# Order of attention groups and of q/k preparation in the rounds of a fused two-layer kernel

## What was changed

A mixed round now runs the four windowed groups of batch b first and then all four causal groups of batch b-1. Near its end it fetches the input of the next round (`fetch(1)`), or takes the rows of h for the last round, and prepares and copies the first pair of groups of the next round, so that the next round (`ready=True`) starts with groups 0 and 1 whose q and k are in their buffers. Which of the three qk buffers a group has is now a table (`QK_OF`). The first mixed round is not `ready`: it fetches its own input and prepares its first pair. The exponential of the key features now goes into `u.o` in place of the rotation's product buffers, which puts `v1_sum` behind `k_feat`. The three mixed rounds are written out, without the loop. The core of the diff:

```diff
@@ -44,6 +44,8 @@
 KS = SLOTS * HD
 KM = KS + 3
 RING = 3
+QK_OF = {4: (0, 1, 2, 1, 0, 1), 8: (0, 1, 2, 0, 1, 2, 0, 2, 0, 1), 0: ()}
 CELLS = 3
 WQ = P + WINDOW
 E_, F_, TOPK = 8, 1024, 2
...
@@ -219,14 +221,18 @@
                 "x2_turn": "x2_take", "k1": "k1_sum", "v1": "v1_sum", "q1": "q_feat", "kv": "kv_mask", "m": "m_take",
                 "a": "a_take", "out1": "y3", "h_turn": "h_take"}
-    def __init__(self, windowed, fetched, route):
-        self.windowed, self.fetched = windowed, fetched
+    def __init__(self, windowed, ready, fetched, coming, route):
         self.groups = len(windowed)
+        self.windowed = windowed + (() if coming is None else (coming, coming))
+        self.ready, self.fetched, self.coming = ready, fetched, coming
+        self.first = 1 if ready else 0
         self.units = [(g, h) for g in range(self.groups) for h in range(2)]
-        self.of_kind = {True: [g for g in range(self.groups) if windowed[g]],
-                        False: [g for g in range(self.groups) if not windowed[g]]}
+        self.of_kind = {w: [g for g in range(self.groups) if windowed[g] == w] for w in (True, False)}
+        self.qk_of = QK_OF[self.groups]
         self.begin()
         if route:
             self.describe_route()
...
@@ -285,18 +296,24 @@
         turned, i = [], 0
         self.cells = [(g, h, t) for g, h in units for t, a, e in self.query_cells(g, h)]
-        fetched = self.fetched and (("refill", 1, NC - 1),) or ()
-        if fetched:
-            add(("source",), "SP", 6.0)
+        first, coming = self.first, self.coming
+        def fetch(late):
+            add(("source", late), "SP", 6.0, ("h_turn", 1, NC - 1) if late else None)
             for y in range(2):
                 for c in range(NC):
-                    add(("fetch", y, c), "PE", 0.45, ("source",))
-                    add(("refill", y, c), "ACT", 0.6, ("fetch", y, c))
+                    add(("fetch", late, y, c), "PE", 0.45, ("source", late), ("out1", 3) if late else None)
+                    add(("refill", late, y, c), "ACT", 0.6, ("fetch", late, y, c))
         def prep(j):
+            of_rows = []
+            if j == groups // 2:
+                of_rows = [("refill", 1, 1, NC - 1) if coming else ("h_take", 1, NC - 1)]
+            elif windowed[2 * j] and self.fetched:
+                of_rows = [("refill", 0, 1, NC - 1)]
             for t in range(NT):
                 n = NT * j + t
-                add(("proj", j, t), "PE", 0.66, *(fetched if windowed[2 * j] else ()),
+                add(("proj", j, t), "PE", 0.66, *of_rows,
                     name("load", 2 * j - 1, 1, 5, None) if t == 0 else None,
                     name("values", 2 * j - 3, 1, NT - 1) if j >= 2 else None)
                 add(("rotate", j, t), "DVE", 0.69, ("proj", j, t), name("add", *divmod(n - 2, NT)) if n >= 2 else None)
...
@@ -318,7 +335,7 @@
                     load(g)
         def load(g, y=None):
-            last = ("power",) + self.last_piece(g - RING, 1) if g >= RING else None
+            last = ("power",) + self.last_piece(self.behind(g), 1) if self.behind(g) is not None else None
             q = 3 if y is None else 2 * y + 1
             for part, kind in enumerate(("high", "mid", "low")):
                 for a in range(2):
...
@@ -378,7 +399,9 @@
                     unit(n, h)
                 if n:
                     softmax(n - 1, h)
-            if n in (2, 4) and n + 2 < groups:
+            if n and n % 2 == 0 and n // 2 + 1 < pairs:
+                if n // 2 + 1 == groups // 2 and coming:
+                    fetch(1)
                 prep(n // 2 + 1)
     def describe_norm(self, name, after, applied):
...
@@ -468,11 +491,10 @@
             for k in (2 * h, 2 * h + 1):
                 add(("k1", k), "PE", 1.75, ("x2_take", h, 1), ("r", 3), ("v0", 3))
                 add(("k1_sum", k), "DVE", 0.7, ("k1", k), ("r", 3), ("v0", 3))
-                add(("k1_exp", k), "ACT", 0.55, ("k1_sum", k), ("k_feat", k - 2) if k >= 2 else None,
-                    ("add", self.groups // 2 - 1, NT - 1))
+                add(("k1_exp", k), "ACT", 0.55, ("k1_sum", k))
                 add(("k_feat", k), "DVE", 0.6, ("k1_exp", k))
                 add(("v1", k), "PE", 1.75, ("x2_take", h, 1))
-                add(("v1_sum", k), "DVE", 0.7, ("v1", k))
+                add(("v1_sum", k), "DVE", 0.7, ("v1", k), ("k_feat", k))
         for h in range(2):
             for c in range(NC):
                 add(("q1", h, c), "PE", 1.75, ("k1", 2 * h + 1), ("v1", 2 * h + 1))
...
@@ -623,22 +646,24 @@
             for x in plan.program["SP"]:
                 kind = x[0]
                 if kind == "source":
-                    sp.dma_start(u.src[:, :, :], next_x.rearrange("o (t p) d -> p (o t) d", p=P)).then_inc(s.src_in, 16)
+                    if x[1]:
+                        done(sp, "h_turn", 1, NC - 1)
+                    sp.dma_start(u.src[:, :, :], (coming_x if x[1] else own_x).rearrange("o (t p) d -> p (o t) d", p=P)).then_inc(s.src_in, 16)
                 elif kind == "load":
                     _, g, a, slot, y = x
                     part = [slot in slots for slots in SLOTS_OF[a]].index(True)
-                    sp.wait_ge((s.high_done, s.mid_done, s.low_done)[part], 4 * (g // 2) + (4 if y is None else 2 * y + 2))
-                    if g >= RING:
-                        sp.wait_ge(s.exp_done, order[("power",) + plan.last_piece(g - RING, 1)] + 1)
+                    sp.wait_ge((s.high_done, s.mid_done, s.low_done)[part], 4 * (g // 2 - plan.first) + (4 if y is None else 2 * y + 2))
+                    if plan.behind(g) is not None:
+                        sp.wait_ge(s.exp_done, order[("power",) + plan.last_piece(plan.behind(g), 1)] + 1)
                     cols = slice(0, T) if y is None else slice(BANK * y, BANK * y + BANK)
-                    sp.dma_start(u.qk[g % RING][HD * slot:HD * slot + HD, HG * a:HG * a + HG, cols],
+                    sp.dma_start(u.qk[plan.qk_of[g]][HD * slot:HD * slot + HD, HG * a:HG * a + HG, cols],
                                  u.split[HG * HD * (g % 2):HG * HD * (g % 2 + 1), a, part, cols]
-                                 ).then_inc(loaded[g if g else groups + y], 16)
+                                 ).then_inc(loaded[g if g else 2 * NG + 2 + y], 16)
                 elif kind == "spread":
                     _, g, h = x
                     n = unit_number(g, h)
                     sp.wait_ge(s.rows_read, n + 1)
-                    sp.dma_start(u.qk[g % RING][KS:KS + 3, 0:HG, BANK * h:BANK * h + BANK], u.mrow[n % 2][0:3 * HG, :]
+                    sp.dma_start(u.qk[plan.qk_of[g]][KS:KS + 3, 0:HG, BANK * h:BANK * h + BANK], u.mrow[n % 2][0:3 * HG, :]
                                  ).then_inc(rows_sent[n % 2], 16)
                 elif kind == "x3_in":
                     sp.dma_start(u.o[:, :, :], x4_dram[bass.ds(route * T, T), :].rearrange("(t p) d -> p t d", p=P)
...
@@ -984,8 +1011,10 @@
                     act.activation(xa[:, 0, BANK * y:BANK * y + BANK], u.psum[:, plan.bank[("back",) + x[1:]], :], ACT.Copy
                                    ).then_inc(s.back_read, 1)
                 elif kind == "refill":
-                    _, y, c = x
+                    _, late, y, c = x
                     act.wait_ge(s.turned_back, n + 1)
+                    if late:
+                        done(act, "out1", 3)
                     act.activation(xa[:, c, BANK * y:BANK * y + BANK], u.psum[:, plan.bank[("fetch",) + x[1:]], :], ACT.Copy
                                    ).then_inc(s.fetched, 1)
...
@@ -1808,18 +1837,22 @@
             later = ctx.enter_context(nc.semaphore("later_weights_in"))
             set_up(nc, ctx, made, a, slots_dram, z_dram, x4_dram, later)
             u = named(made)
-            near, far = (True,) * NG, (False,) * (NG // 2)
-            def attend(windowed, ahead=None, route=None, later=None):
-                next_x = a["x"][bass.ds(ahead, 1), :, :] if ahead is not None and later is None else None
-                attend_and_pass_on(nc, u, rounds, windowed, ahead, next_x, route, later, slots_gathered, slots_dram, z_dram, x4_dram)
+            near, far = (True,) * NG, (False,) * NG
+            def rows_of(batch):
+                return a["x"][bass.ds(batch, 1), :, :]
+            def attend(windowed, **which):
+                attend_and_pass_on(nc, u, rounds, windowed, slots_gathered=slots_gathered, slots_dram=slots_dram, z_dram=z_dram,
+                                   x4_dram=x4_dram, **which)
                 clear(nc, rounds)
-            attend(near, 0, later=later)
-            attend(far + near + far, 1)
-            with nc.Fori(1, B - 1) as b:
-                attend(far + near + far, b + 1, b - 1)
-            attend(far + far, None, B - 2)
-            attend((), None, B - 1)
+            attend(near, ahead=0, later=later)
+            for b in range(1, B):
+                more = b < B - 1
```

(62 more changed lines are left out.)

## What the kernel has to compute

```python
# layer 0: attention with a window, then a gated mix
q, k, v = heads(x @ w_qkv.T); q, k = rotary(q), rotary(k)
allowed = (j <= i) & (i - j < 64)
x1 = norm(x + softmax(where(allowed, q @ k.T * scale, -inf)) @ v @ w_out.T)
x2 = norm(x1 + sigmoid(xr @ W_r) * (relu(xk @ W_k) ** 2 @ W_v))   # xr, xk: mixes of x1 and x1 one token earlier
# layer 1: linear attention, then a block with causal attention and experts
x3 = norm(x2 + linear_attention(x2))
h  = norm(x3, g, b)
x4 = x3 + causal_softmax_attention(h @ Wqkv) @ Wproj              # all earlier keys
z  = norm(x4, g, b); top 2 of 8 experts by z @ Wgate, capacity 1024
out = norm(x4 + gate * expert(z))
```

## The kernel as it stood

| | us |
|---|---|
| median of three runs (lowest, highest) | 2194.8 (2194.42, 2198.81) |
| the profiled execution's own time | 2197.95 |
| its span | 2196.2 |

### Profiler output for the unedited kernel

The page is one execution under the profiler, slowest core; times in us unless marked ns, Lnnn a source line. Parts: engine busy times, 40 slices in busy tenths (PEclk is TensorE's granted clock), DMA queues, the critical chain, the costliest instruction groups (busy, mean ns, idle before and its releaser), DMA issues. The chain is left out here.

```text
span 2196.2 us, 33587 instructions
## 1 busy us (share of the span) xinstructions
PE 1874.8 (85%) x11092; PEld 1115.5 (51%) x11092; DVE 1030.1 (47%) x2379; ACT 900.9 (41%) x1855; POOL 684.8 (31%) x991
## 2 busy tenths in 40 slices
PE   4998699899889989996998999699844999999990
PEld 2566345555443655554355555433332666666660
DVE  2456465487375547745744784576430000000014
ACT  1453255446527443662554465347511222222212
POOL 4203234213253320326232132532144233333220
PEclk8999799999979999997999999889956999999995
DMA  5600305520141543005044400423032233333215
GB/s 162 83 2 1 91 7 76 74 29 1 41 96 29 64 64 41 2 21 112 26 59 60 59 1 1 92 56 48 2 105 89 70 75 77 77 68 65 43 17 163
DMA packets 96381, 123.47 MB, mean 56 GB/s; under 512 B 15328, under 2 KB 69536, under 8 KB 96048
## 3 DMA queue, kind: packets, MB, share of 16 engines
q1 hardware_dynamic: 81360, 104.39, 23.8%
q0 software_dynamic: 14848, 16.85, 4.7%
HBM read 44.85 MB, written 25.58 MB: 32 GB/s over the span
## 5 line engine op out<-in xcount | busy, mean ns | idle before, releaser
L948 ACT ACTIVATE b_probs<-b_psum 128x512 f32<-128x512 f32 (+3 forms) x896 | 430.6, 538 | 266.2 <-PE b_psum L821 255.9
L1187 DVE TENSOR_REDUCE b_mneg<-b_psum 128x2 f32<-128x384 f32 (+5 forms) x608 | 337.8, 593 | 150.3 <-PE b_psum L805 144.8
L805 PE MATMUL b_psum<-b_qk 96*128 96x192 bf16 (+4 forms) x1280 | 325.9, 325 | 10.9 <-DVE b_mhalf L1187 5.6
L821 PE MATMUL b_psum<-b_qk 99*128 99x512 bf16 (+5 forms) x1344 | 295.0, 295 | 12.1 <-ACT b_probs L948 6.7
L836 PE MATMUL b_psum<-b_probs,b_v 128*32 128x512 f32 (+5 forms) x2688 | 234.3, 424 | 1.4 <-issue 1.3
L1552 DVE TENSOR_TENSOR b_ye<-b_psum,b_b2b 128x512 f32<-128x512 f32 x32 | 22.1, 692 | 429.1 <-PE b_psum L1507 423.6
L1507 PE MATMUL b_psum<-b_w,b_hid 128*128 128x256 f32 x1024 | 222.4, 379 | 0.8 <-ACT b_hid L1531 0.8
L1498 PE MATMUL b_psum<-b_xgt,b_w 128*128 128x512 f32 x512 | 222.2, 594 | 0.0
L1531 ACT ACTIVATE b_hid<-b_psum,b_b 128x512 f32<-128x512 f32 x128 | 88.0, 688 | 318.3 <-PE b_psum L1498 317.6
L1507 PEld LDWEIGHTS b_psum<-b_w,b_hid 128*128 128x128 f32 x1024 | 193.9, 190 | 27.6 <-ACT b_hid L1531 1.6
L821 PEld LDWEIGHTS b_psum<-b_qk 99*128 99x128 bf16 x1344 | 125.2, 100 | 145.4 <-ACT b_probs L948 72.7
(11 more groups left out here) (212 smaller groups left out, 2611.5 us busy)
## 6 DMA issues: line engine op xcount, KB each, us to landing
b_qk<-b_split SPq DMA_DIRECT2D x324, 128.0 KB, 5.8
b_w<-in_W SPq DMA_DIRECT2D x16, 1024.0 KB
b_qk<-b_split SPq DMA_DIRECT2D x120, 64.0 KB, 2.6
b_src<-in_x SPq DMA_DIRECT2D x4, 1024.0 KB, 5.7
before_last_norm<-b_early SPq DMA_DIRECT2D x4, 1024.0 KB, 4.5
b_o<-before_last_norm SPq DMA_DIRECT2D x4, 1024.0 KB
before_last_norm<-b_o SPq DMA_DIRECT2D x4, 1024.0 KB
normed<-b_y SPq DMA_DIRECT2D x4, 1024.0 KB, 4.5
```

The lines of the kernel that those rows point to most:

```text
L805: ins = pe.matmul(out[:, i, :], q[0:KS, h, P * t:P * t + P], q[0:KS, HG + h, a:e], start=not last, stop=True, skip_group_check=True)
L821: ins = pe.matmul(out[:, i, :], q[0:KM, HG + h, P * t:P * t + P], q[0:KM, h, a:e], start=not windowed[g], stop=True, skip_group_check=True)
L948: act.activation(probs_of((g, h2, t))[:, heads[0]:heads[-1] + 1, a - BANK * h2:e - BANK * h2], bank, ACT.Exp, scale=SCALE).then_inc(s.exp_ ...
L1187: dve.tensor_reduce(out, in_bank(("max",) + x[1:], heads, e - a), AX.X, ALU.max, negate=True).then_inc(s.max_read, 1)
```

## Forecast, written ahead of the run

TensorE was taken to bound the attention rounds except at their borders, which cost 83 us. Gains of 58 and 4 less losses of 8 and 14 gave 40 us, so 2155 us, with a range of 2125 to 2192.

## Timing with the edit

Run time went up by 0.92%.

| | before | changed |
|---|---|---|
| median us | 2196.81 (4 runs) | 2219.82 (4 runs: 2210.68 to 2221.04) |
| ratio, 95% interval | | 1.0092 [1.0057, 1.0126] |
| span of the profiled execution | 2196.2 | 2209.0 |

The account below looks back on a forecast made before the run.

Parts of the forecast that it names:

- The step that failed: At the three later round borders: the change keeps TensorE's waits at the change of blocks, 25 us in sum.
- 14 us for new waits: Loss taken for moved copies waiting for a free qk buffer and the late fetch waiting for the layer's end.
- about 58 us: Rest of the 83 us border cost, at round starts (preparation, copies, first causal group): off the path in ready rounds.
- 4 for the loop: Border wait of 11.4 us may come down to about 7 without the loop, a gain of 4 us.
- about 8 us lost: First mixed round still prepares its first pair, now behind the input's 5.7 us copy and transposes: about 8 us lost.
- Its places to hide: Round-start work goes beside the last causal groups; the layer's serial chain hides behind four causal groups, not two; unsized.
- The way to the other side: Round ends: late pair's preparation exposed behind layer chain and buffer; 58 us only move, about 2210 us; slower 0.10.

## Review

### Why the prediction was wrong

Forecast were 2155 us; measured were 2219.82, 1.0092 times the time before. **The main cause is that the copies of the late pair (the first two groups of the next round, prepared near the end of a round) are not done when the round's compute is.** The step that failed says that the change keeps TensorE's waits at the change of blocks between rounds, 25 us in sum. They became 49.2 us (16.4, 15.3 and 17.5). At the end of the first mixed round 24 copies of 128 KB are issued from 620.0 to 637.6 us and keep the DMA engines busy to about 645, while TensorE has been idle since 636.1; SyncE waits for them until 646.7, and the next round may begin only when they have landed and the semaphores are cleared, at 652.5. With half of these copies left out, and every instruction else in its place, the three waits fell to 6.3, 6.3 and 6.6 us and the kernel took 2188.64 us, 0.9949 times the time before: 31 us less than the changed kernel (give or take some 9), and faster than the one before. That kernel leaves out copies that the work needs; it prices them and can't replace the changed one.

**A term that was missing: the buffer table of the rounds with four groups.** The prediction took 14 us for new waits, for a free qk buffer at the late pair and for the end of the layer. At the late pair no wait for a buffer shows: from 585 us to the end of the first mixed round the queue's waits ahead of these copies are for the splits, the row maxima and the transposes ahead of the fetch, none of them for the exponentials that free a buffer. The buffer wait came elsewhere. The new table (which of the three buffers each group uses) also sends group 3 of a four-group round into the buffer of group 1 instead of that of group 0, so its copies wait for a later group's exponentials, in rounds that have no late pair to gain from. The first round grew by 13.5 us. With that single entry put back it took 233.6 us again, as before, and the kernel 2204.15 us, 1.0026 times before: the entry costs 14.5 us, give or take some 8.

**Starts of rounds, "about 58 us" and 4 for the loop: near in size, as a net of several effects.** The prediction took the preparation at the start of the later rounds off the path. With half of the copies out, the last three rounds take 366.6, 375.8 and 187.6 us against 395.2, 391.0 and 207.3 before, 63.4 less. This holds the gain of ready starts, the cost of the new order and the missing copies together, so that it meets the sum is in part luck. With the loop written out and no late pair the 11.4 us border took 6.6 us, which fits the 4; the order of the groups was changed in that run too.

**First mixed round, "about 8 us lost": the fetch is sized right, the round is not.** The 8 us were for the input's copy and its transposes ahead of the first projection. TensorE waits 12.2 us there, but 6.7 of them are the change of blocks; 5.5 us of copy and 4.0 to the first projection are in the open. Without the copy and its wait the round took 5.7 us less, 399.8, and the kernel 2207.85 us, 10 less by the ratios, give or take some 8. But the round grew by 40.1 us, from 365.4 to 405.5. About 10 are the border: with half of the late copies out it took 395.5. With the new order and no late pair at all it took 381.3, which is 16 us for the order, the fetch in them. The 14 that remain are put down to a fifth pair, since this round prepares one for itself and one for the next; no run shows that by itself. Only the last round has a pair less in return, and it gained 19.9.

**Its places to hide: half right.** The prediction put the late pair's work beside the last causal groups, and had the layer's serial chain hide behind four causal groups in place of two. The first is so: between the store of x3 (581.8 us) and its last product (636.1) TensorE was busy 51.5 of 54.3 us, and with each round preparing its own pair the kernel took 2259.89 us, 1.0265 times before, so the late pair wins back 38 us, give or take some 10. The second is not borne out. With the new order and no late pair the chain ended 370.5, 393.6 and 395.7 us after the start of the mixed rounds, against 354.8, 382.7 and 380.4 before, and these rounds were 40.2 us longer in sum. Each fetched its own input first, which is part of that; for the rest, the new order itself, the prediction had no term, and no run shows it alone in a round that starts with ready groups. What brings the chain forward is the ready start, to 309.0 and 326.2 us in the two mixed rounds that have one. The late pair stands behind that chain: fetch, transposes, eight projections and splits fill 38 us, from 581.8 to the first copy at 620.0, and the copies have landed 27 us later, when TensorE has been idle for 10. The way to the other side that the prediction named, an exposed end of every round, is what happened, in part: some 10 us a border are exposed, not the whole preparation.

If the three effects add up, which was not run, 2220 less 31, 14.5 and 5.7 to 10 gives about 2164 to 2169, an estimate within the range of the forecast. The mechanism of the gain was there; what was missed are the copies at the end of a round, the buffer table and the price of the order.

The Trainium skill, "DMA: Bandwidth & Descriptors", section "Rules for kernel authors", says that spreading DMAs over the issuing engines does not raise their bandwidth, as all use the same 16 DMA engines, and only saves issue time. By that rule a second queue would not end these copies sooner. The trace agrees so far as it goes: the DMA engines are nine tenths busy or more from about 622 to 644 us, at 103 to 162 GB/s. No run here issued them from two queues. The same section of the Trainium skill advises to issue a DMA early and wait for it late. Here the wait stood at the end of the block, right behind the issue, and lasted 9.1 us in the first mixed round.

### What to carry to other kernels

Work that is moved to the end of a block is hidden only if its last transfer lands before the last product. Find the chain that it stands behind, and add up the bytes at the rate that the DMA engines showed, from the moment the first copy can be issued, and compare that with the compute that is left. When a buffer ring becomes a table, read for each entry, in each kind of round, which group frees the buffer. Where a scheduler makes the instruction order, an experiment that removes work must keep the order: the same 12 copies left out gave 5 us with a new schedule and 31 us with the old one.

### What the runs showed of the hardware

Copies of 16 partitions by 4 by 1024 bf16 (128 KB) inside SBUF filled all DMA engines at 103 to 162 GB/s: 24 of them, 3.1 MB, took 25 us although the queue had issued them in 17.6. A change of blocks with the clearing of the semaphores took TensorE 6.3 to 7.3 us in straight code where nothing was in flight, and 11.4 us between the two passes of the loop. A wait that the profile puts down to a DMA can hold such a change of blocks: of 12.2 us named for the input's copy, 7.0 stayed when the copy was gone. The first round, whose code was the same in six of these kernels, ended at 245.9 to 250.1 us in their traces, so a difference of 4 us in one round between two single traces carries nothing.
